# One-pass norm pairs, clearing and loading inside the first norm, and a two-phase context attention in a four-layer transformer kernel

### Which function is being tuned?

```python
x = x + L0_xattn(ctx, layernorm(x), ...)      # inside: latents = layernorm(latents) * ln2_w + ln2_b; context = layernorm(ctx) * ln1_w + ln1_b
x = x + L0_ffn(layernorm(x), ...)             # top-1 experts
x = x + L1_xattn(layernorm(x), ctx, ...)      # context attention, 16 heads of 16, stage C
x = x + L1_ffn(layernorm(x), ...)             # top-2 experts, sinkhorn
x = x + L2_xattn(layernorm(x), ctx, ctx, ...) # context attention, stage E
x = x + L2_ffn(layernorm(x), ...)             # h = n + attention(rmsnorm(n) * ln1_w); h + experts(rmsnorm(h) * ln2_w)
x = x + L3_xattn(ctx, layernorm(x))           # alignment
x = x + L3_ffn(layernorm(x), ...)             # soft slots
```

### What was edited?

`norm_stage` takes up to five blocks in one group, loads ScalarE's logarithm table at its start, puts the scale on in VectorE's multiply and the shift on in ScalarE. It can wait for loads block by block, run GpSimd work beside the norm, compute the norm of a norm from one variance (`twice`), and write a second, scaled result from the same centred block (`also`). The loads ahead of A, the first weights of its attention and the clearing of its buffers (now by GpSimd) go into one such stage; the zeroing of `scratch_B_in` moves to the end of A. F's norm and RMS norm become one stage. Context attention first computes all maxima (four heads' keys side by side, rounded operands, three pairs of banks) and all query projections, then walks through the 16 steps; ScalarE copies numerator and denominator out before VectorE divides.

```diff
-def norm_stage(nc, stage, consts, jobs, rms=False, early=()):
-    GROUP = 4
+def norm_stage(nc, stage, consts, jobs, rms=False, early=(), arrivals=None, small=None, meanwhile=None):
+    GROUP = 5
...
+                    for semaphore, value in arrivals[n] if arrivals else []:
+                        pe.wait_ge(semaphore, value)
...
+                    for c in range(C):
+                        dve.scalar_tensor_tensor(out=dst[:, c, t0:t0 + w], in0=centred(n)[:, c], scalar=scale[:, c:c + 1],
+                                                 in1=rstd[:, n, 0:w], op0=ALU.mult, op1=ALU.mult).then_inc(normed, 1)
...
+                act.activation(first_log[:, :], eps, ACT.Ln)
...
+                    if n in again:
+                        act.activation(logvar2[:, n, 0:w], ps[:, n, 0:w], ACT.Ln, bias=twice_eps,
+                                       scale=1.0 + EPS).then_inc(log2_ready, 1)
+                    if twice:
+                        act.activation(logvar[:, n, 0:w], ps[:, n, 0:w], ACT.Ln, bias=twice_eps, scale=1.0 + EPS).then_inc(log_ready, 1)
...
+                        act.activation(dst[:, c, t0:t0 + w], dst[:, c, t0:t0 + w], ACT.Identity,
+                                       bias=shift[0][:, c:c + 1]).then_inc(shifted, 1)
+            if meanwhile:
                 @block.gpsimd
                 def _(pool):
-                    for n in affine:
...
-                                pool.tensor_scalar(part, part, scale[:, c:c + 1], shift[:, c:c + 1],
-                                                   ALU.mult, ALU.add).then_inc(scaled, 1)
+                    meanwhile(pool)
...
+        def clear(pool):
+            pool.memset(zeros[:, :], 0.0)
+            for buf in (k_two, q_two, k_one):
+                pool.memset(buf[:, :, :, :].bitcast(F32), 0.0).then_inc(zeroed, 1)
...
+        norm([(wqkv[:, :, :, :], w_qkv[slice(0, 1)].rearrange("o p t c n -> p (o t) c n"), in_loaded),
+              (wo[:, :], w_o[slice(0, 1)].rearrange("o p n -> p (o n)"), out_loaded)], clear)
...
+            zero_rows(sp, t["scratch_B_in"], zeros, slots_zeroed)
...
-            for buf in (q_two, k_one, k_two, v_tok):
-                dve.memset(buf[:, :, :, :] if buf is v_tok else buf[:, :, :, :].bitcast(F32), 0.0).then_inc(s["zeroed"], 1)
...
@@ context_attention, TensorE
+                    for h in range(2):
+                        rr = half_of(h)
+                        mm = pe.matmul(ps[:, piece_bank(p) + h, 0:QUAD], q_round[rr, g, n * P:(n + 1) * P],
+                                       k_quad[rr, n * P // S, g, :, :].rearrange("p i k -> p (i k)"), start=True, stop=True)
...
+            for n in range(TILES):
+                if n % TB == 0:
+                    pe.wait_ge(s["side_read"], 1 + max(i for i, job in enumerate(SIDES) if job[:2] == (Q, n // TB)))
+                maxima(n)
+                if n in AFTER_TILE:
+                    side(AFTER_TILE[n])
...
             for k in range(STEPS):
...
-                    if n - 1 < TILES:
-                        pe.wait_ge(s["max_ready"], n)
-                    else:
-                        pe.wait_ge(s["exp_ready"], 2 * k)
+                    pe.wait_ge(s["exp_ready"], 2 * k)
                 scores(k)
-                for job in Q_AT.get(k, []):
-                    pe.wait_ge(s["rows_ready"], k + 1)
-                    project_q(*job)
...
-                if n < TILES:
-                    pe.wait_ge(s["q_ready"], 2 * (n // TB) + 2)
-                    pe.wait_ge(s["exp_ready"], 2 * k + 2)
-                    maxima(n)
                 if k:
                     attend(k - 1)
-                if n < TILES:
-                    pe.wait_ge(s["max_ready"], n + 1)
-                    pe.wait_ge(s["q_ready"], q_asked(k))
-                    turn(n, 0).then_inc(s["rows_ps"], 1)
+                if k >= 6 and (k - 6) % 4 < C:
+                    leave(*divmod(k - 6, 4))
@@ context_attention, ScalarE
+            def evict(n):
+                act.wait_ge(s["out_ps"], 2 * n + 2)
+                wait(act, s["attended_ready"], n)
+                act.activation(num[:, :], ps[:, NUM, :], ACT.Copy).then_inc(s["num_ready"], 1)
+                act.activation(den[:, :], ps[:, DEN, :], ACT.Copy).then_inc(s["den_ready"], 1)
@@ program
-            norm_stage(nc, "nA1", consts, norm_jobs(x, y))
-            norm_stage(nc, "nA2", consts, norm_jobs(y, y, scale=lnw["ln2_w"], shift=lnw["ln2_b"])
-                       + [(ctx, ctx_n, 0, B * CTX, lnw["ln1_w"], lnw["ln1_b"])])
+            jobs = norm_jobs(x, y, scale=lnw["ln2_w"], shift=lnw["ln2_b"], twice=True) \
+                + [(ctx, ctx_n, 0, B * CTX, lnw["ln1_w"], (lnw["ln1_b"], False), None)]
...
-            norm_stage(nc, "nF1", consts, norm_jobs(y, r, scale=lnw["ln1_w"]), rms=True)
+            norm_stage(nc, "nF", consts, norm_jobs(x, y, also=(r, lnw["ln1_w"])), small=(lnw_loaded, 32),
+                       early=[(v[:, :], t["F_" + k], lnw_loaded) for k, v in lnw.items()])
```

More of the change, by code:

```diff
@@ L80, in _ @@
                 sp.wait_ge(loaded, 16 * len(pairs))
-def norm_stage(nc, stage, consts, jobs, rms=False, early=()):
-    GROUP = 4
-    groups = [range(n, min(n + GROUP, len(jobs))) for n in range(0, len(jobs), GROUP)]
+def norm_stage(nc, stage, consts, jobs, rms=False, early=(), arrivals=None, small=None, meanwhile=None):
+    GROUP = 5
+    assert len(jobs) <= GROUP
     with ExitStack() as stack:
@@ L92, in norm_stage @@
         rstd = sc.sb("rstd", [P, GROUP, BLK])
+        again = [n for n, job in enumerate(jobs) if job[6] is not None]
+        logvar2, rstd2 = (sc.sb(n, [P, GROUP, BLK]) if again else None for n in ("logvar2", "rstd2"))
+        first_log = sc.sb("first_log", [P, 1])
         ps = sc.psum()
@@ L95, in norm_stage @@
         var_ready, log_ready, rstd_ready = sc.sem("var_ready"), sc.sem("log_ready"), sc.sem("rstd_ready")
-        normed, scaled = sc.sem("normed"), sc.sem("scaled")
-        affine = [n for n, job in enumerate(jobs) if job[4] is not None]
+        log2_ready, rstd2_ready, scaled = sc.sem("log2_ready"), sc.sem("rstd2_ready"), sc.sem("scaled")
+        normed, shifted = sc.sem("normed"), sc.sem("shifted")
+        eps, twice_eps = consts["eps"][:, 0:1], consts["eps"][:, 1:2]
         def centred(n):
-            src, dst, t0, w, _, _ = jobs[n]
+            src, dst, t0, w = jobs[n][:4]
             return (src if rms else dst)[:, :, t0:t0 + w]
@@ L138, in _ @@
             def _(dve):
[L139 to L148, removed]
-                        dve.tensor_tensor(dst[:, :, t0:t0 + w], centred(n),
-                                          rstd[:, n % GROUP, 0:w].unsqueeze(1).broadcast_to([P, C, w]),
-                                          ALU.mult).then_inc(normed, 1)
+                if small:
+                    dve.wait_ge(*small)
@@ new lines, in _ @@
+                for n in range(len(jobs)) if not rms else []:
+                    src, dst, t0, w = jobs[n][:4]
+                    dve.wait_ge(mean_ready, n + 1)
+                    dve.tensor_tensor(centred(n), src[:, :, t0:t0 + w], ps[:, n, 0:w].unsqueeze(1).broadcast_to([P, C, w]),
+                                      ALU.subtract).then_inc(centred_ready, 1)
+                for n, (_, dst, t0, w, scale, _, also) in enumerate(jobs):
+                    if also is not None:
+                        dst2, scale2 = also
+                        dve.wait_ge(rstd2_ready, n + 1)
+                        for c in range(C):
+                            dve.scalar_tensor_tensor(out=dst2[:, c, t0:t0 + w], in0=centred(n)[:, c], scalar=scale2[:, c:c + 1],
+                                                     in1=rstd2[:, n, 0:w], op0=ALU.mult, op1=ALU.mult).then_inc(scaled, 1)
+                        dve.wait_ge(scaled, C * (n + 1))
+                    dve.wait_ge(rstd_ready, n + 1)
+                    if scale is None:
+                        dve.tensor_tensor(dst[:, :, t0:t0 + w], centred(n),
+                                          rstd[:, n, 0:w].unsqueeze(1).broadcast_to([P, C, w]), ALU.mult).then_inc(normed, C)
+                        continue
+                    for c in range(C):
+                        dve.scalar_tensor_tensor(out=dst[:, c, t0:t0 + w], in0=centred(n)[:, c], scalar=scale[:, c:c + 1],
+                                                 in1=rstd[:, n, 0:w], op0=ALU.mult, op1=ALU.mult).then_inc(normed, 1)
@@ L175, in norm_stage @@
-            if affine:
+                if small:
+                    act.wait_ge(*small)
+                act.activation(first_log[:, :], eps, ACT.Ln)
+                for n in range(len(jobs)):
+                    if not rms:
+                        act.wait_ge(centred_ready, n + 1)
+                    act.activation(squared[:, n, :, 0:jobs[n][3]], centred(n), ACT.Square).then_inc(squared_ready, 1)
+                for n, job in enumerate(jobs):
+                    w, twice = job[3], job[5] is not None and job[5][1]
```

(183 more changed lines are left out.)

177 lines of the change are left out of this document (67 added, 110 removed).

### What does the profiler show before the change?

How to read it: one execution, slowest core, us unless ns; L and a number is a source line. 1 busy time by engine, 2 the same in 40 slices (tenths; PEclk the granted TensorE clock), 3 DMA queues, 4 the chain that set the end, 5 groups by cost and what they waited for, 6 DMA issues and landing times. The chain is left out here.

```text
span 3804.0 us, 43141 instructions
## 1 busy us (share of the span) xinstructions
PE 2949.8 (78%) x14954; PEld 1718.2 (45%) x14954; DVE 2119.6 (56%) x3882; ACT 1495.8 (39%) x2092; POOL 1004.3 (26%) x598
## 2 busy tenths in 40 slices
PE   3899999999995668459878599999629960049989
PEld 1545555555542543159842233333229950024457
DVE  3655555555542334548634478788338836853365
ACT  2244544444443323236422245555516620012254
POOL 1355556564654410133200100000143310001100
PEclk7899999999997788679988689999859985569999
DMA  3010000000021420146410000000035511000060
GB/s 73 5 47 25 6 6 0 6 6 2 3 67 38 146 62 1 48 158 218 156 34 1 11 4 3 4 5 2 2 126 205 215 57 17 4 22 22 34 222 23
DMA packets 87103, 198.24 MB, mean 52 GB/s; under 512 B 20387, under 2 KB 62755, under 8 KB 78880
## 3 DMA queue, kind: packets, MB, share of 16 engines
q0 software_dynamic: 18480, 108.86, 7.9%
q1 hardware_dynamic: 64608, 83.35, 7.3%
q10 hardware_dynamic: 3856, 3.95, 0.5%
HBM read 146.10 MB, written 49.76 MB: 51 GB/s over the span
## 5 line engine op out<-in xcount | busy, mean ns | idle before, releaser
L621 POOL TENSOR_TENSOR A_key_sums<-A_key_sums,A_probs 128x1024 f32<-128x1024 f32 (+1 forms) x224 | 526.7, 2370 | 228.1 <-ACT A_probs L514 228.1
L514 ACT ACTIVATE A_probs<-A_banks 128x512 f32<-128x512 f32 (+1 forms) x576 | 329.1, 597 | 385.9 <-PE A_banks L434 383.7
L564 DVE TENSOR_REDUCE A_part_max<-A_banks 128x1 f32<-128x367 f32 x768 | 353.9, 530 | 157.0 <-PE A_banks L355 155.6
L1850 DVE TENSOR_REDUCE F_part_max<-F_banks 128x1 f32<-128x512 f32 x512 | 325.0, 683 | 59.2 <-PE F_banks L1703 56.3
L1796 ACT ACTIVATE F_probs<-F_banks 128x1024 f32<-128x1024 f32 x256 | 248.0, 1022 | 237.8 <-PE F_banks L1749 237.5
L383 PE MATMUL A_banks<-A_probs,A_v_tok 128*64 128x512 f32 x1152 | 278.7, 605 | 0.0
L432 PE MATMUL A_banks<-A_q_one,A_k_one 128*128 128x512 f32 (+1 forms) x576 | 256.4, 445 | 26.2 <-ACT A_probs L514 23.1
L184 POOL TENSOR_SCALAR F_r<-F_r,F_ln_w 128x512 f32<-128x512 f32 x16 | 28.7, 1812 | 786.2 <-DVE F_r L149 786.2
L355 PE MATMUL A_banks<-A_k_one,A_q_one 128*128 128x368 f32 x768 | 230.2, 382 | 6.8 <-ACT A_v_tok L494 6.4
L434 PE MATMUL A_banks<-A_q_two,A_k_two 128*128 128x512 f32 (+1 forms) x576 | 227.4, 395 | 0.0
L355 PEld LDWEIGHTS A_banks<-A_k_one,A_q_one 128*128 128x128 f32 x768 | 147.3, 192 | 94.8 <-DVE A_part_max L564 58.6
(11 more groups left out here) (585 smaller groups left out, 6276.6 us busy)
## 6 DMA issues: line engine op xcount, KB each, us to landing
Hm_staged<-in_H_w SPq DMA_DIRECT2D x6, 1024.0 KB, 5.3
moe_in_D<-A_zeros SPq DMA_DIRECT2D x1, 6003.0 KB, 25.2
moe_in_F<-A_zeros SPq DMA_DIRECT2D x1, 6003.0 KB, 25.8
D_tile_in<-moe_in_D SPq DMA_DIRECT2D x23, 261.0 KB, 4.9
F_tile_in<-moe_in_F SPq DMA_DIRECT2D x23, 261.0 KB, 4.8
H_phi<-in_H_w SPq DMA_DIRECT2D x5, 1024.0 KB, 5.5
H_w<-in_H_w SPq DMA_DIRECT2D x5, 1024.0 KB, 4.8
D_y_tok<-moe_out_D SPq DMA_DIRECT2D x8, 512.0 KB, 5.5
```

The costliest lines, as they stand in the source:

```text
L514: act.activation(probs[0:kw, j, kt % RING, blk * BLK:(blk + 1) * BLK], ps[0:kw, half % 3, :], ACT.Exp, scale=1.0 / 8.0).then_inc(s["exp_re ...
L564: dve.tensor_reduce(part_max[:, i // 3, i % 3:i % 3 + 1], ps[:, MAX_BANKS[i % 3], 0:PIECE], AX.X, ALU.max).then_inc(s["piece_max"], 1)
L621: pool.tensor_tensor(key_sums[0:kw, j, :], before, probs[0:kw, j, kt % RING, :], ALU.add).then_inc(s["summed"], 1)
L1850: op = dve.tensor_reduce(part_max[:, maximum_at(hd, qt), kb:kb + 1], bank, AX.X, ALU.max)
```

### How long did it take before?

| what | before |
|---|---|
| time, median of 3 (lowest to highest) | 3796.7 us (3793.91 to 3797.34) |
| profiled execution: own time, span | 3805.84 us, 3804.0 us |
| PE, DVE, ACT, POOL busy | 2949.8, 2119.6, 1495.8, 1004.3 us |
| first matmul of the first norm | at 15.75 us |
| granted TensorE clock at 1417 to 1500 us (stage C) | 0.83 |
| scale pass of GpSimd in F's two RMS norms (L184) | x16, 28.7 us busy |

### Did it help?

The kernel now needs 3.3% less time.

| what | before | after |
|---|---|---|
| time, median of 4 (lowest to highest) | 3797.02 us (3793.91 to 3803.38) | 3674.03 us (3673.01 to 3679.95) |
| profiled execution: own time, span | 3805.84 us, 3804.0 us | 3673.01 us, 3671.1 us |
| PE, DVE, ACT, POOL busy | 2949.8, 2119.6, 1495.8, 1004.3 us | 2888.3, 2097.6, 1504.0, 990.2 us |

The kernel after takes 0.9671 of the time before (95% interval 0.9656 to 0.9687), which is 119 to 131 us less.

What follows compares the result with a forecast made beforehand. No single engine was taken to bound the kernel where the change acts, but three serial stretches. The terms 53.5 + 23.5 + 9.5 + 38 = 124.5 us off gave 3672 us, range 3640 to 3700 us.

Steps and rivals of the forecast that it cites:

- Start: Before latent attention: one norm serves both, GpSimd clears meanwhile, projection starts near 39.5 us, not 93.18; 53.5 us off.
- Norm pair: Ahead of self-attention: a single pass without GpSimd's pass ends near 2120 us instead of 2143.3; 23.5 us off.
- RMS norm of the experts: Behind self-attention: the expert norm loses the same GpSimd pass; 9.5 us off.
- Context attention: Both context stages: maxima moved ahead shorten the steps from 109 to 64 us; 19 us off each, 38 in all.
- what holds the maxima phase: Context attention: 12 more tiles at VectorE's 1.44 us, plus pipeline fill, cost 23 to 28 us.
- The way to end slower: Both context stages: longer waits lower TensorE's clock from 0.83 to 0.5, losing some 48 us each; 3806 us, chance 0.02.

### Why the prediction came out close, and which of its steps were off

The kernel fell from 3797.02 to 3674.03 us, against a forecast of 3672. The main cause is that the change shortens stretches that all engines pass one after another, in four places, and nothing after them waits longer for it: the stages that it doesn't touch differ by -5.3 to +1.5 us between the two traces. The four gains are about 54 us at the start, 39 in the two context attentions, 26 in the norm pair before self-attention and 9 to 10.5 in the RMS norm after it. Runs that put one part back bear out the context attentions, the clearing at the start and the single pass of the norm pair. No run puts back the second norm at the start or GpSimd's scale passes alone; for these the two traces, before and after, are the evidence.

- **Start, 53.5 us forecast, 54.5 measured to the first projection.** One norm instead of two, and GpSimd clearing beside it. With the clearing put back on VectorE behind the norm, projection started 20.3 us later (58.99 us instead of 38.69) and the kernel took 3701.27 us. The forecast had the norm start at 10.5 us; it started at 11.71, since its first mean waits for the last of the small weight vectors, which are queued behind the activations. From there to the first projection it took 27.0 us. The forecast's terms for this, 24.5 us of the old norm and 3 more for context and affine, give 27.5 and a projection at 38.0, where the forecast wrote 39.5; the surplus of 1.5 us nearly cancels the late start.
- **Norm pair, 23.5 us forecast, 25.9 measured.** The forecast had the one pass end 30.8 us after its first mean (2120 less 2089.2), though its terms, 2.4 us more on ScalarE and VectorE's 4.6 us a second time behind the first norm's 21.5, give 28.5. It ended after 28.4 us, but with other terms. The first multiply came only 0.9 us later: the doubled logarithms took 4.7 us instead of 2.4, but they began 11.1 us after the first mean instead of 12.5, as their table is loaded while the first means run. VectorE's part took 10.7 us instead of 4.6, 6.0 more. The Trainium skill, ScalarE: Activation LUTs, What ACT_TABLE_LOAD costs, measures such a load at about 1283 ns; the trace has 1.28 us. With two norm stages put back, but with the scale kept on VectorE, the kernel took 3688.67 us; the two stages lasted 41.5 us against 54.6 before and 28.7 with one pass. So half of the gain is the single pass; the other half, 13.1 us, is the scale that GpSimd no longer does behind everybody else together with the load stage that is gone.
- **RMS norm of the experts, 9.5 us forecast.** From the first multiply to the router's first matmul it took 16.2 us before and 5.7 after, 10.5 less: GpSimd's eight passes took 14.38 us there, while VectorE now multiplies by both factors in 5.39. The Trainium skill, GPSIMD Engine Reference, Engine selection, sends elementwise work on a tile to VectorE and calls GpSimd roughly line-rate for one input. For this scale GpSimd took 1557 ns on 128x512 (median) and VectorE 744 ns for two inputs, so the trace doesn't bear the second half out here. It does for GpSimd's scale and shift in one instruction, ahead of latent attention in the kernel before: 762 ns (median) on 128x512. So it is the scale alone that was slow on GpSimd; why, no run shows, and whether a shift of zero would have been faster was not tested.
- **Context attention, 38 us forecast, 38.8 measured.** The forecast said that a step is long because the next tile's maxima, their transposition and the projections stand in it, and that a step of scores and exponential alone would take 3.45 us, 4.95 with an output projection. It took 3.35 and 5.02, and the 16 steps 64.8 us (forecast 64) instead of 110.7. With the old function put back the kernel took 3715.6 us. With the new order but plain float32 maxima it took 3683.65: the order, with what came with it, carries about three quarters (32.0 of 41.6 us) and the rounded operands the rest, about 10 us.
- **The step that was off: what holds the maxima phase.** The forecast priced it by VectorE's reductions plus a fill, 23 to 28 us more; it cost 26.7 more, but not for that reason alone. VectorE was busy for 24.27 of 34.3 us. Where a query projection of 1.98 us stands between two tiles on TensorE, a tile takes 2.4 us (0.55 of maxima, then the projection) and VectorE, done in 1.51, idles for 0.8 to 0.9; only tiles without a projection run at VectorE's pace. Plain maxima, at 1.31 us a tile instead of 0.55, are 12 us more for 16 tiles but lengthened the phase by only 4.2 us. Part of them went into VectorE's time; part was made up by the granted clock, which was 1.00 in that phase and 0.93 with rounded operands, where one projection took 2.86 us instead of 1.98. How much each made up is open.
- **The way to end slower.** The forecast's rival had TensorE's granted clock fall to 0.5 through both stages. The clock rose instead, from 0.84 in the old steps to 0.93 in the new, where TensorE was busy for 61.41 of 64.8 us against 97.85 of 110.7. Only in the first 7.3 us of the new steps was it at 0.50, the lower of its two levels, after TensorE had waited 1.8 us for the last reductions and then transposed them and multiplied the bias; four scores took 2.0 us there and 1.1 later.

That the total came within 2 us is in part luck. The sum of the four terms in the traces is about 130 us where the forecast had 124.5, and the medians differ by 123. The profiled execution of before was 8.8 us above its median; that, and not a loss somewhere, is where the difference can lie, though the traces don't place it. The experts of self-attention's layer were 5.3 us shorter in the trace without being changed; from F's norm to the alignment's norm, four kernels with the same code there took 969.7 to 975.7 us, so a difference of that size is not a finding.

### What carries over to other kernels?

Between stages that end for all engines together, look at the engine that ends last and at what it does then. Here clearing that could run earlier cost 20.3 us, and a second sweep over the same blocks ahead of self-attention cost 12.8. In a software pipeline, add up what stands between one use of the limiting unit and the next; work for later steps that shares its banks and its TensorE queue can be cheaper in a phase of its own: here twelve tiles of maxima, with their transposition and six query projections, cost 26.7 us as a phase and 45.9 us inside the steps of one context attention. In such a phase the long matmuls of another kind leave the consumer idle, here 0.8 to 0.9 us each; spreading them so that its buffers bridge them was not tested.

### What did the runs show of the hardware?

Matmuls with 64 rows and 308 columns took 0.55 us for four from rounded float32 and 1.31 us for the same four from plain float32, which stand as eight records in the trace: 2.4 times as long. TensorE, busy for 36.75 of 38.5 us in that phase with plain operands, had a granted clock of 1.00 there, against 0.93 with rounded ones, where it was busy for 27.73 of 34.3 us.

GpSimd's multiply by one factor per partition took twice as long as its multiply and add with two, on tiles of the same size. Instructions of the kernel before, F's scale and latent attention's scale and shift (shortest, median and longest in ns):

```profile
L184 POOL TENSOR_SCALAR F_r<-F_r,F_ln_w x16: 1557/1557/3526, 2129.0 to 2757.5; 128x512 f32<-128x512 f32 x16
L186 POOL TENSOR_SCALAR g_y<-g_y,A_ln_w,A_ln_b x8: 756/762/3769, 61.6 to 69.9; 128x512 f32<-128x512 f32 x8
```

For clearing 128x4408, which reads no tile, GpSimd and VectorE took about the same, 3.77 and 3.73 us.

With the logarithm's table loaded at the start of the norm, ScalarE's squares and logarithms both ran with no load between, and the next load stood only before the exponentials (2012.81 us in the norm pair ahead of self-attention). The Trainium skill, ScalarE: Activation LUTs, Table sets: the hidden batching unit, says that cheap functions such as copy and identity are in every set. The squares behave here as if they were among them. The same section puts logarithm and exponential into one set, with a single load for the two. The traces differ and decide: a load of 1.28 us stands between them in every norm of this case.
